# A four-network GNN kernel on one core: loops over edge groups written out, gather indices held in SBUF, semaphores cleared by runs of numbers

### What does this kernel compute?

```python
h = relu(layernorm(x));  x = x + gat(gat(h))            # two GAT convolutions, softmax over the edges of a dst
h = relu(layernorm(x));  x = x + transformer(h)         # 8 heads: q[dst]*k[src], softmax, sum of a*v[src], then MLP
h = relu(layernorm(x));  x = x + max_layer(h, weight)   # segment_max of h[dst]@Wd + h[src]@Ws + w*ww + bm, then MLP
h = relu(layernorm(x));  x = x + mean(h[src] by dst)    # segment_sum / count
```

### What was edited?

There are four edits.

1. `groups_loop` writes out all 104 groups: no `Fori`, no loop variable, all waits against constants, columns of groups constants. What is still worked out in registers is the run-time column from `load_bases`. The program grows with it: DVE from 4386 rows of the order of instructions to 36826, PE from 1537 to 9702.
2. `src_idx` is an SBUF tile that lives through the whole program. `prepare_and_first` writes it directly and stores nothing; the loads of indices at the start of four phases and the loads per group in TR are gone, with the waits for them. POOL uses one form of gathers in all phases.
3. In TR, `base` holds six groups (BASES) in a ring and SP loads the bases of group g+2 with one small DMA in group g, behind a wait for `added`; DVE and SP wait for `base_in` before they load registers from it.
4. Semaphores are cleared by runs of consecutive numbers, one operation for each run.

```diff
         def __exit__(self, *exc):
             done = super().__exit__(*exc)
-            for semaphore in self.semaphores:
-                nc.gpsimd.sem_clear(semaphore)
+            numbers = sorted(semaphore.num for semaphore in self.semaphores)
+            starts = [n for n in numbers if n - 1 not in numbers]
+            ends = [n + 1 for n in numbers if n + 1 not in numbers]
+            for a, b in zip(starts, ends):
+                nc.gpsimd.sem_clear(range(a, b))
...
     def groups_loop(eng, body):
-        turns = (NG - SLOTS - 1) // SLOTS
-        for g in range(SLOTS):
-            body(g, g)
-        with eng.Fori(0, turns) as i:
-            for slot in range(SLOTS):
-                body(i * SLOTS + (SLOTS + slot), slot)
-        for g in range(SLOTS * (turns + 1), NG):
+        for g in range(NG):
             body(g, g % SLOTS)
...
-    src_idx = dram("src_idx", (P, NCH), i32)
+    src_idx = sbuf(whole, "src_idx", [P, NCH], i32)
...
-    def pool_gathers_in_line(pool, idx_in, used, per_group, table, idx, rows):
-        pool.wait_ge(idx_in, 16)
+    def pool_gathers(pool, used, per_group, table, rows):
         for g in range(NG):
...
-                                        in_offset=bass.IndirectOffsetOnAxis(ap=idx[:, g * G + k:g * G + k + 1], axis=0)
+                                        in_offset=bass.IndirectOffsetOnAxis(ap=src_idx[:, g * G + k:g * G + k + 1], axis=0)
...
-                    sp.dma_start(idx[:], src_idx).then_inc(idx_in, 16)
...
+                    def load_base(g):
+                        wait(sp, added, (g - BASES + 1) * G)
+                        sp.dma_start(base[:, g % BASES * G:(g % BASES + 1) * G], win_base[g * G:(g + 1) * G].rearrange("(a c) -> a c", a=1)
+                                     ).then_inc(base_in[g % BASES], 16)
+                    load_base(0)
+                    load_base(1)
                     def load_group(g, slot):
-                        for j in range(QUADS):
-                            wait(sp, rows_in[slot][j], gathered(g, slot))
-                        sp.wait_ge(begun, 1)
-                        sp.dma_start(idx[slot][:], src_idx[:, ds(g * G, G)]).then_inc(idx_in[slot], 16)
...
                     def load_q(g, j):
-                        at = load_bases(base, g * G + j * QUAD, QUAD, SP_ONLY)
+                        sp.wait_ge(base_in[g % BASES], 16 * (g // BASES + 1))
+                        at = load_bases(base, g % BASES * G + j * QUAD, QUAD, SP_ONLY)
...
                     def body(g, slot):
                         load_group(g, slot)
+                        if g + 2 < NG:
+                            load_base(g + 2)
```

More of the change, by code:

```diff
@@ L1260, in _ @@
                 def _(pool):
-                    pool_gathers_in_line(pool, idx_in, summed, QUADS, table1, idx, rows)
+                    pool_gathers(pool, summed, QUADS, table1, rows)
                 @block.vector
@@ L1416, in edges_transformer @@
             sm = Softmax(ctx, HEADS, begun)
-            idx = [sbuf(ctx, f"idx{n}", [P, G], i32) for n in range(SLOTS)]
             rows = [sbuf(ctx, f"rows{n}", [P, G, 2 * C_IN]) for n in range(SLOTS)]
@@ L1421, in edges_transformer @@
             weight = sbuf(ctx, "weight", [P, G, HD, HEADS])
-            base = sbuf(ctx, "base", [1, NCH], i32)
+            BASES = 6
+            base = sbuf(ctx, "base", [1, BASES * G], i32)
+            base_in = [sem(ctx, f"base_in{n}") for n in range(BASES)]
             q_win = [sbuf(ctx, f"q_win{n}", [P, QUAD, C_IN]) for n in range(2)]
@@ L1428, in edges_transformer @@
             local_in = [sem(ctx, f"local_in{n}") for n in range(SLOTS)]
-            fixed_in, idx_in = sem(ctx, "fixed_in"), [sem(ctx, f"idx_in{n}") for n in range(SLOTS)]
             q_win_in = [sem(ctx, f"q_win_in{n}") for n in range(2)]
@@ L1480, in _ @@
                 def _(pool):
[L1481 removed]
+                    pool_gathers(pool, summed, PAIRS, kv_rows, rows)
                 @block.vector
@@ L2134, in _ @@
                 def _(pool):
-                    pool_gathers_in_line(pool, idx_in, messages, QUADS, zs_rows, idx, rows)
+                    pool_gathers(pool, messages, QUADS, zs_rows, rows)
                 @block.vector
@@ L2400, in edges_mean @@
             fixed_in = sem(ctx, "fixed_in")
-            idx_in, local_in = sem(ctx, "idx_in"), [sem(ctx, f"local_in{m}") for m in range(SLOTS)]
+            local_in = [sem(ctx, f"local_in{m}") for m in range(SLOTS)]
             hot_ready, summed, added = (sem(ctx, n) for n in ("hot_ready", "summed", "added"))
@@ L2411, in _ @@
                 def _(pool):
-                    pool_gathers_in_line(pool, idx_in, summed, QUADS, h3_rows, idx, rows)
+                    pool_gathers(pool, summed, QUADS, h3_rows, rows)
                 @block.vector
```

35 lines of the change are left out of this document (7 added, 28 removed).

### Where does the old version spend its time?

How to read it: one execution, slowest core, us unless ns; L and a number is a source line. 1 busy time by engine, 2 the same in 40 slices (tenths; PEclk the granted TensorE clock), 3 DMA queues, 4 the chain that set the end, 5 groups by cost and what they waited for, 6 DMA issues and landing times. The chain is left out here.

```text
span 14244.2 us, 186720 instructions
## 1 busy us (share of the span) xinstructions
PE 8002.5 (56%) x37318; PEld 6036.3 (42%) x37318; DVE 7240.1 (51%) x26040; ACT 4314.7 (30%) x11172; POOL 8259.8 (58%) x8474
## 2 busy tenths in 40 slices
PE   4333333343333334666666668788888884455556
PEld 3222222332222223666666665466666652222224
DVE  4444444554444445566666665344444463444444
ACT  3444444434444444444444444311011120000000
POOL 3666655545555554555555552466666646666664
PEclk6555555555555555888888888777777776766766
DMA  3111111111111112544444443222222241111112
GB/s 68 25 25 25 25 25 25 22 39 25 25 25 25 25 25 52 156 122 124 123 123 122 124 121 84 87 90 89 89 89 89 89 119 46 46 46 46 46 46 68
DMA packets 773799, 949.02 MB, mean 67 GB/s; under 512 B 272562, under 2 KB 556674, under 8 KB 759480
## 3 DMA queue, kind: packets, MB, share of 16 engines
q0 software_dynamic: 292864, 549.20, 16.2%
q1 hardware_dynamic: 480104, 392.61, 9.2%
HBM read 859.74 MB, written 96.62 MB: 67 GB/s over the span
## 5 line engine op out<-in xcount | busy, mean ns | idle before, releaser
L1201 POOL DMA_INDIRECT rows<-table,idx x3328 | 3199.7, 961 | 2404.1 <-issue 909.6
L1392 PE MATMUL window<-hot,rows 128*66 128x128 f32 x6656 | 1669.4, 425 | 1771.6 <-ACT hot L1366 894.8
L1187 POOL DMA_INDIRECT rows<-kv_rows,idx x1664 | 1605.3, 965 | 1211.2 <-PE window L1670 444.4
L1201 POOL DMA_INDIRECT rows<-zs_rows,idx x1664 | 1641.7, 987 | 827.2 <-issue 448.5
L1392 PEld LDWEIGHTS window<-hot,rows 128*66 128x66 f32 x6656 | 1298.4, 227 | 1897.1 <-issue 1449.4
L1201 POOL DMA_INDIRECT rows<-h_rows,idx x1664 | 1624.0, 976 | 798.4 <-issue 473.5
L1279 DVE SCALAR_TENSOR_TENSOR picked<-consts,local,acc 128x128 f32<-128x128 f32 x3328 | 1148.6, 345 | 1541.6 <-issue 1510.1
L1366 ACT ACTIVATE hot<-hot,weight,minus 128x128 f32<-128x128 f32 x3328 | 1369.8, 482 | 1770.4 <-DVE rescale L1340 1384.0
L1301 DVE SCALAR_TENSOR_TENSOR acc<-acc,rescale,window 66x128 f32 x3328 | 1135.1, 341 | 1048.2 <-issue 983.1
L2469 PE MATMUL window<-hot,rows 128*128 128x128 f32 x3328 | 678.7, 366 | 1217.6 <-DVE hot L2077 909.0
L2469 PEld LDWEIGHTS window<-hot,rows 128*128 128x128 f32 x3328 | 579.0, 261 | 1741.6 <-issue 893.2
(11 more groups left out here) (233 smaller groups left out, 13874.5 us busy)
## 6 DMA issues: line engine op xcount, KB each, us to landing
q_win<-q_rows SPq DMA_DIRECT2D x1664, 64.0 KB
start<-start_row SPq DMA_DIRECT2D x104, 1024.0 KB
rows<-table,idx POOLq DMA_INDIRECT x3328
rows<-kv_rows,idx POOLq DMA_INDIRECT x1664
rows<-zs_rows,idx POOLq DMA_INDIRECT x1664
rows<-h_rows,idx POOLq DMA_INDIRECT x1664
x<-xn SPq DMA_DIRECT2D x75, 224.0 KB
x<-x SPq DMA_DIRECT2D x75, 224.0 KB
```

The source lines that it names most:

```text
L1187: pool.indirect_dma_start(out=rows[slot][:, k, :], out_offset=None, in_=table[:, :], in_offset=bass.IndirectOffsetOnAxis(ap=idx[slot][:, k ...
L1201: pool.indirect_dma_start(out=rows[slot][:, k, :], out_offset=None, in_=table[:, :], in_offset=bass.IndirectOffsetOnAxis(ap=idx[:, g * G + ...
L1392: last = nc.tensor.matmul(window[0:ROW1, j, k % QUAD, :], rows[before][:, k, :], hot[j][:, k % QUAD, :], start=True, stop=True)
```

### How fast was the old version?

| | us |
|---|---|
| median of 3 runs (lowest to highest) | 14266.52 (14251.20 to 14273.78) |
| the profiled execution, its own time | 14246.09 |
| span of the profile | 14244.2 |
| GAT1, from its first scored group on (188 to 2836) | 2648 |
| GAT2 (2964 to 5640) | 2676 |
| TR (5820 to 8668) | 2848 |
| MAX (9088 to 11595) | 2507 |
| MEAN (11724 to 14159) | 2435 |

### Did it help?

The kernel now needs 4.4% less time.

The changed kernel takes **13631.42 us** (median of 4, 13620.20 to 13665.23) where the kernel before, beside it, takes 14260.68 (median of 4): 0.9562 of it, interval 0.9543 to 0.9581, 629 us less. The forecast was 12820, 1440 less. The time lies inside the range, near the first rival's 13600; of the 1440 us that the sum gave, the change brought 629.

The account below looks back on a forecast made before the run. DVE's sequencer was taken to bound GAT and MEAN, with the gathers next. GAT 935, MEAN 241, TR 187, MAX 62 and starts 25 sum to 1450 us off 14246.09, 12796; forecast 12820 us, range 12300 to 13750.

Parts of the forecast that it names:

- the first rival: DVE's register operations of about 0.7 us stay in GAT and MEAN: 669 us off, 13600 us; chance 0.18.
- 16 of them take 20.2 us. That is a floor: GAT: gathers of 0.963 us, the next begun 0.30 us later, set a group's least period; the loop lies 5 us above.
- POOL is late next at 20.2: GAT: if slow register operations go, DVE needs 13.6 us a group, so POOL's gathers bound at 20.2.
- MEAN's floor of 20.4: MEAN: gathers of 0.976 us each bound a group at 20.4 us; 21.1 was forecast, 241 us less.
- 0.9 us for gathers that come late: GAT: allowance a group above the gathers' 20.2 us, giving 21.1 and 935 us less over 208 groups.
- The written-out rows: GAT2's third group, outside the loop with gathers under way: DVE took 11.07 us for 13 chunks, 13.6 a group.
- TR: TR phase: 1.2 us a group from the jump and 0.6 from register steps, 187 us less over 104 groups.
- MAX: MAX phase: 0.6 us a group, 62 us less; upper end 4.0 a group, with PE working without a gap.
- Starts: Phase starts: index loads and semaphore clears saved, together 25 us less, ends 0 and 40.
- The second rival: Straight code stops every engine 2.65 us a group, costing TR and MAX: 900 us off, 13370 us; chance 0.13.
- the stop of 2.65 us: GAT2's written-out part: DVE stood still once with "issue" as reason, ahead of 3026.33 us.
- The third: Rival: slow stretches beside POOL's gathers grow as these run nearly without pause: 537 us more, 14800 us; chance 0.10.

### Why was the prediction wrong, step by step?

**The step that failed** is the one that bounds a group: "16 of them take 20.2 us. That is a floor", and with it "POOL is late next at 20.2" and MEAN's floor of 20.4. The 1.26 us came from two gathers that followed each other in the timeline; what a thousand of them sustain is 1.40. MEAN at 23.14 and MAX at 23.59 were 0.7 and 1.2 us above the real floor of 22.4 before anything was changed, and there was little to gain in MEAN (0.7 us a group at most, some 77 us, for 241). Put through the prediction's own sum with 22.4 + 0.9 for 21.1, in GAT as in MEAN, GAT gives 5324 - 208 x 23.3 = 478 and MEAN 12: 478 + 12 + 187 + 62 + 25 = 764 instead of 1450. The sum is 835 us above the measured 615, and the floor makes 686 of them.

**GAT's other 135 us** (478 against 343): I took 0.9 us for gathers that come late; 1.5 to 1.6 lie above 22.4. The long register operations went with the loop, as forecast, though not by the cause: what makes them slow in GAT's and MEAN's loops stays open. In their place came late waits, 603.6 us ahead of the adds where there were 417.2. These need close gathers, as the runs without gathers and with gathers at 1.49 show. The first rival, "the slow stretches stay", met the time (669 off against 629) largely by luck: its sign of a period above 23 came, but SP's issues have no part in it, and the maxima of 0.7 to 1.4 us by which it was to be known are gone from the adds and rare on the picks.

**The written-out rows** that I chose by were right on what DVE needs: 13.6 a group, 13.9 without gathers. They say what the consumer needs and nothing of what the producer can sustain. In GAT2's third group POOL was still within the first 180 gathers of its phase.

**TR**: right in size (187 forecast, 224 measured), wrong in reason. It was to come from the jump and the register steps; the loops alone give TR 0.11 us a group. What held TR was for the most part the group's load of indices with its waits on SP and POOL; put back, it costs 1.44. I had counted that as "one DMA for one". And "the new wait asks for the adds of four groups ago, which is behind what DVE has done" was wrong: SP does wait there, 96.2 us in 84 groups. What that wait costs wasn't measured.

**MAX**: 13 us for 62. The gathers' floor of 22.4, if it holds in MAX as in MEAN, leaves 1.2 of 23.59, and PE's 20.1 a group, which I took for the end, is 13.9 without gathers, at a granted clock of 1.00; so the jump was covered by the gathers, as far as is shown. **Starts**: 24 us for 25.

**The second rival** (straight code stops every engine) is out: PE's loop form changes no period, and with gathers 1.49 us apart the adds are late by 4.0 us in 83 groups. So the stop of 2.65 us most likely belonged to the gathers too; with gathers at 1.49 it isn't there in GAT2's written-out groups. The Trainium skill (Runtime: NRT & Kernel Launch, section Instruction fetch mechanics) says of straight code that prefetch hides most of the cost; that run agrees, 3.4 us of "issue" ahead of 1322 adds and 148.4 ahead of as many picks, 1.8 a group. **The third**, slower, had the place right, beside gathers nearly without a pause, but not the price: POOL pauses behind the others, and in the timeline above a stretch ends with such a pause. The Trainium skill's rule on a block that DVE's and SP's sequencers share (Perfetto Trace Analysis, section DMA Instruction, HWDGE) has no support here: without SP's loads MEAN is where it was, 23.02 us a group.

### What carries over to other kernels?

Take a producer's floor from a long stretch in which nothing holds it up, not from the distance of two instructions in a timeline. If no such stretch is in the trace, a run with the consumers taken away shows it. Where a stage's period is already near its neighbours' (MEAN, MAX and GAT lay within 2.6 us of each other with quite different work), look for a bound that they share before summing what each could lose. And where many engines are late at once for no reason that the profile names, slow the busiest issuer down a little before rewriting the others: one memset gave the old loops 324 of the change's 629 us.

### What was not expected of the hardware?

In MEAN gathers by indirect DMA sustain one in 1.40 us, of 128 rows as of 32, though POOL can start them 1.25 or 1.17 us apart until it is 27 us ahead. While they follow each other that closely, and in GAT up to 1.45 us apart, instructions of other engines come late that have nothing to do with them: one activation of one element for each gather, 1.40 us instead of 0.097. At 1.49 us apart the written-out adds of GAT1 wait 4.0 us in 83 groups and PE's weight loads in MEAN wait for rows alone. What it is that gathers and the instructions of the other engines share stays open; DMA engines are busy for 0.18 of the time in MEAN and 32 rows do as 128, so it is hardly the transfers. Why DVE's register operations are slow in the loops of GAT and MEAN and not in those of TR (46 to 53 ns ahead of its adds) stays open as well. All executions here were recorded by the profiler, so it can't be told either whether the recording has a part in it. The Trainium skill (NOTIFIC — the notification-queue block, section 7.1 Overflow) says that the block that writes the records holds up the engines rather than lose a record inside it; no run here shows that. Why TR is 0.9 us a group slower at 1.41 us and not at 1.49 stays open too.
